# Cross attention fused with its projection: other places for projection, mixes, banks and long pieces

## The edit

The cross queries are stored by batch (`[B, P, 2 * KC, S]`), so that a tile is stored in the pieces of it that belong to one batch, and four heads are loaded as one run. The 24 matmuls of half a tile are placed one by one, over 13 slots, none of them a slot with a mix; they were placed in threes, in 8 slots. The three chunks of a mix stand in one slot. Four banks for scores become three, two for transposes become three, and the copy out stands one slot later. The split of the output weights, and centring, maximum, rounding and copying of a tile, are done in halves. Other offsets move to suit. In the diff, `...` stands for lines left out, mostly counts of semaphores and offsets.

```diff
-    def job(self, dram, high, raw, rest):
+    def job(self, dram, high, raw, rest, pieces=1):
 
         for k in range(KC):
-            self.loaded.append(self.sem(f"{self.name}_loaded{len(self.chunks)}"))
-            self.chunks.append((dram[k * P:(k + 1) * P, :], high[:, k, :], raw[:, k, :], rest[:, k, :]))
+            for piece in range(pieces):
+                cols = slice(piece * D // pieces, (piece + 1) * D // pieces)
+                self.loaded.append(self.sem(f"{self.name}_loaded{len(self.chunks)}"))
+                self.chunks.append((dram[k * P:(k + 1) * P, cols], high[:, k, cols], raw[:, k, cols], rest[:, k, cols]))
...
+def batches_of(t):
+
+    parts, start = [], 0
+    while start < P:
+        b, token = divmod(t * P + start, S)
+        parts.append((b, token, start, min(S - token, P - start)))
+        start += parts[-1][3]
+    return parts
...
-                pool.dma_start(q_out[:, :, ds(at.t * P, P)], as32(qT[:, :, :, :].rearrange("p a m n -> p (a m) n"))).then_inc(out_stored[at], 16)
+                for b, token, start, size in batches_of(at.t):
+                    pool.dma_start(q_out[b, :, :, token:token + size],
+                                   as32(qT[:, :, :, start:start + size].rearrange("p a m n -> p (a m) n"))).then_inc(out_stored[at], 16)
...
+    SCORES = 3
+    TURNED = 3
     TURN_LAG = 12
-    COPY_LAG = 13
+    COPY_LAG = 14
     QUARTER = 2 * QUADS
     HALF_HEADS = H // 2
     HALVES = 2 * B
     ATT = 3
-    MIX_AT = [(23, 25, 26), (22, 23, 24)]
-    PRODUCT_AT = (0, 1, 3, 5, 7, 9, 10, 12)
+    MIX_AT = 24
+    PASSES = 3 * KC
+    HALF_AT = 17
...
-    begin = [H * (ready[t] + 1) + 26 for t in range(TILES)]
-    TURN_X = 47
-    SLOTS = range(begin[-1] + 56)
+    begin = [H * (ready[t] + 1) + 27 for t in range(TILES)]
+    TURN_X = 50
+
+
+    pass_slots = [[o for o in range(HALF_AT * half, HALF_AT * half + 15) if (begin[0] + o - MIX_AT) % QUARTER] for half in range(2)]
+    SLOTS = range(begin[-1] + 58)
...
-                    src = q[part, n % 2 * QUADS:(n % 2 + 1) * QUADS, :, n // 2 * S:(n // 2 + 1) * S].rearrange("m (j d) n -> d (m j) n", d=DH)
-                    sp.dma_start(as32(q_in[n % 2][place * DH:(place + 1) * DH, :, :]), src).then_inc(q_loaded[n % 2], 16)
+                    src = q[n // 2, :, part * KC + n % 2 * HPG:part * KC + (n % 2 + 1) * HPG, :].rearrange("(j d) m n -> d j (m n)", d=DH)
+                    sp.dma_start(as32(q_in[n % 2][place * DH:(place + 1) * DH, :, :, :].rearrange("d j m n -> d j (m n)")), src).then_inc(q_loaded[n % 2], 16)
...
+            def centre(t, half):
+                cols = slice(half * HALF, (half + 1) * HALF)
+                act.wait_ge(minus_done, t + 1)
+                if t > 0:
+                    act.wait_ge(whole_done, 2 * (t - 1) + half + 1)
+                act.activation(centred[:, cols], xsum[t % 2][:, cols], ACT.Identity, bias=minus[:, t:t + 1]).then_inc(centred_done, 1)
+
+            def lift(t, half):
+                cols = slice(half * HALF, (half + 1) * HALF)
+                act.wait_ge(step_inverse, t + 1)
+                act.activation(centred[:, cols], centred[:, cols], ACT.Identity, bias=round_up[:, 0:1], scale=most[:, 3:4]).then_inc(rounded, 1)
+
+            def take_turned(t, half):
+                rows = slice(half * KC // 2, (half + 1) * KC // 2)
+                act.wait_ge(x_turned, t + 1)
+                if t > 0:
+
+                    act.wait_ge(xq_stored, 16 * t)
+                act.activation(result[:, rows, :], turned_x[turn_index["tile", t] % TURNED][:, rows, :], ACT.Copy).then_inc(x_taken, 1)
...
+            def find_most(t, half):
+                cols = slice(half * HALF, (half + 1) * HALF)
+                dve.wait_ge(centred_done, 2 * t + half + 1)
+                dve.tensor_reduce(most[:, half:half + 1], centred[:, cols], AX.X, ALU.max, apply_absolute_value=True).then_inc(most_done, 1)
+
+            def join_most(t):
+                dve.wait_ge(most_done, 2 * (t + 1))
+                dve.tensor_tensor(most[:, 2:3], most[:, 0:1], most[:, 1:2], ALU.max).then_inc(most_joined, 1)
...
-                if h >= QUADS:
-
-                    pe.wait_ge(bias_done, h - QUADS + 1)
-                pe.matmul(score[j][0:S, 0:S2P], q_in[n % 2][:, h % HALF_HEADS, :], k_in[n % 2][:, j, :], start=True, stop=True).then_inc(scored, 1)
+                if h >= SCORES:
+
+                    pe.wait_ge(bias_done, h - SCORES + 1)
+                pe.matmul(score[h % SCORES][0:S, 0:S2P], q_in[n % 2][:, j, h % HALF_HEADS // QUADS, :], k_in[n % 2][:, j, :], start=True, stop=True).then_inc(scored, 1)
...
-                if i >= 2:
-                    kind, before = turns[i - 2]
+                if i >= TURNED:
+                    kind, before = turns[i - TURNED]
                     if kind == "tile":
-                        pe.wait_ge(x_taken, before + 1)
+                        pe.wait_ge(x_taken, 2 * (before + 1))
                     else:
                         pe.wait_ge(act_copied if before % 2 == 0 else dve_copied, before // 2 + 1)
-                return i % 2
+                return i % TURNED
...
-            def project(t, half, k):
-                if k == 0:
+            def project(t, half, step):
+                k, term = divmod(step, 3)
+                if step == 0:
                     if half == 0:
                         pe.wait_ge(rest_taken, parts_until[2 * ready[t] + 1])
                     if 2 * t + half > 0:
 
                         pe.wait_ge(added, 2 * t + half)
-                if t == 0 and half == 0:
-                    pe.wait_ge(split.rest_done, k + 1)
-                cols = slice(half * HALF, (half + 1) * HALF)
-                ins = product(pe, acc[:, :], (att_high[t % ATT][:, k, :], att_rest[t % ATT][:, k, :]), [part[:, k, cols] for part in wo], k == 0, k == KC - 1)
-                if k == KC - 1:
+                if t == 0 and term == 0:
+                    pe.wait_ge(split.rest_done, 2 * k + half + 1)
+                lhs = (att_high, att_high, att_rest)[term][t % ATT]
+                rhs = (wo[0], wo[1], wo[0])[term]
+                ins = pe.matmul(acc[:, :], lhs[:, k, :], rhs[:, k, half * HALF:(half + 1) * HALF], start=step == 0, stop=step == PASSES - 1)
+                if step == PASSES - 1:
                     ins.then_inc(projected, 1)
...
             for s in SLOTS:
                 for half in range(2):
-                    for k in range(KC):
-                        t = tile_at(s, 16 * half + PRODUCT_AT[k])
+                    for step in range(PASSES):
+                        t = tile_at(s, pass_slots[half][step * len(pass_slots[half]) // PASSES])
                         if t is not None:
-                            project(t, half, k)
+                            project(t, half, step)
                 if s + LEAD < HEADS:
                     scores(s + LEAD)
                 if 0 <= s - TURN_LAG < HEADS:
                     turn_p(s - TURN_LAG)
-                for Q in range(HEADS // QUARTER):
+                Q = (s - MIX_AT) // QUARTER
+                if (s - MIX_AT) % QUARTER == 0 and 0 <= Q < HEADS // QUARTER:
                     for c in range(CH):
-                        if s == QUARTER * Q + MIX_AT[Q % 2][c]:
-                            mix(Q, c)
+                        mix(Q, c)
```

More of the change, by code:

```diff
@@ L1059, in output_block @@
         turn_taken = Signal(sem, f"{n}_turn_taken")
-        out_stored = Signal(sem, f"{n}_out_stored", per=1 if query else 2, dma=True)
+        out_stored = Signal(sem, f"{n}_out_stored", per=2, dma=True)
         if query:
@@ L1373, in fused_cross_block @@
         mem, psum = memory(nc, ctx)
-        q_in = [mem(f"x_q{i}", [3 * DH, HALF_HEADS, S], F32R) for i in range(2)]
+        q_in = [mem(f"x_q{i}", [3 * DH, QUADS, HPG, S], F32R) for i in range(2)]
         k_in = [mem(f"x_k{i}", [3 * DH, QUADS, S2P], F32R) for i in range(2)]
@@ L1393, in fused_cross_block @@
         split = WeightSplitInPlace(sem, "x_w")
-        split.job(woT, wo[0], wo_raw, wo_rest)
+        split.job(woT, wo[0], wo_raw, wo_rest, pieces=2)
         att_high = [mem(f"x_att{i}_high", [P, KC, P], F32R) for i in range(ATT)]
@@ L1404, in fused_cross_block @@
         centred = mem("x_centred", [P, D], F32)
-        most = mem("x_most", [P, 2], F32)
+        most = mem("x_most", [P, 4], F32)
         step = mem("x_step", [P, TILES], F32)
@@ L1409, in fused_cross_block @@
         result = mem("x_xqT", [P, KC, P], BF16)
[L1411 to L1415, removed]
+        score = [psum(f"x_score{i}", [P, HALF]) for i in range(SCORES)]
+        with ExitStack() as given_up:
+            turned_p = [given_up.enter_context(nc.psum_tensor(f"x_turned_p{i}", [P, QUADS, P], F32)) for i in range(TURNED)]
+        turned_x = [psum(f"x_turned_x{i}", [P, KC, P], BF16) for i in range(TURNED)]
         mixed = psum("x_mixed", [P, QUADS, P])
@@ L1430, in fused_cross_block @@
```

(82 more changed lines are left out.)

## What the kernel has to compute

```python
x = x + attn(layernorm(x))                      # 32 heads of 32, causal, ALiBi
x = x + cross(layernorm(x), context, mask)      # below
x = x + ffn(layernorm(x))                       # 8-bit fake-quantized gated FFN

# cross: 32 query heads of 32, 8 groups of keys and values
query, key, value = q @ w_q.T, k @ w_k.T, v @ w_v.T
scores = einsum('bghnd,bgsd->bghns', query, key) / 32 ** 0.5
scores = where(mask, scores, finfo.min)
out = einsum('bghns,bgsd->bghnd', softmax(scores), value)
return out.transpose(0, 3, 1, 2, 4).reshape(b, n, 1024) @ w_out.T
```

## Where the time went without the edit

| | |
|---|---|
| time, median of 3 runs | 2669.11 us (2663.01 to 2669.41) |
| profiled execution, its time | 2663.95 us |
| its span | 2662.2 us |
| TensorE busy | 2389.3 us (90%) |
| VectorE busy | 1480.6 us (56%) |
| ScalarE busy | 1143.5 us (43%) |
| GpSimd busy | 763.8 us (29%) |
| first and last score of the cross stage start at | 1553.6 and 2162.4 us |
| first matmul of the feed-forward stage starts at | 2215.5 us |

### Profiler output for the unedited kernel

One profiled execution on the slowest core, in us unless ns is written; L12 is line 12 of the kernel. 1 busy time (PEld: TensorE's weight loads), 2 busy tenths in 40 slices (PEclk: granted clock), 3 DMA queues, 4 the chain that ended last, 5 costly groups with the idle time before them and its releaser, 6 DMA issues. The chain is left out here.

```text
span 2662.2 us, 43214 instructions
## 1 busy us (share of the span) xinstructions
PE 2389.3 (90%) x15596; PEld 1781.6 (67%) x15596; DVE 1480.6 (56%) x3691; ACT 1143.5 (43%) x3015; POOL 763.8 (29%) x862
## 2 busy tenths in 40 slices
PE   7978886967799999979999948999999996999998
PEld 6866665755688888867888836777767773444444
DVE  5646654443566655544233247787778763555554
ACT  2103233333455655553111147787778752222221
POOL 2342321000234333320000035555555531222221
PEclk9998987988899999989999968999989997999999
DMA  5537877996644444434333273344544436111110
GB/s 191 189 148 260 224 213 241 225 247 172 200 147 155 150 163 141 142 129 175 119 114 105 82 185 70 94 115 115 139 95 114 116 122 247 40 40 41 59 40 32
DMA packets 185494, 372.59 MB, mean 140 GB/s; under 512 B 84288, under 2 KB 119872, under 8 KB 176736
## 3 DMA queue, kind: packets, MB, share of 16 engines
q1 hardware_dynamic: 170032, 337.99, 42.7%
q10 hardware_dynamic: 11456, 17.33, 2.1%
q0 software_dynamic: 3808, 14.68, 1.9%
HBM read 249.75 MB, written 120.20 MB: 139 GB/s over the span
## 5 line engine op out<-in xcount | busy, mean ns | idle before, releaser
L1524 ACT ACTIVATE x_prob<-x_prob,x_least 112x375 f32<-112x375 f32 x512 | 307.2, 602 | 44.4 <-DVE x_least L1592 39.6
L1703 PE MATMUL x_turned_p<-x_ident,x_prob 112*125 112x112 f32 x1536 | 263.9, 283 | 30.3 <-DVE x_probT L1513 12.6
L1703 PEld LDWEIGHTS x_turned_p<-x_ident,x_prob 112*125 112x125 f32 x1536 | 247.8, 199 | 63.2 <-issue 35.7
L1592 DVE CUSTOM_DVE_ANT_0 x_prob<-x_score,x_hide 112x375 f32<-112x375 f32 x512 | 264.6, 544 | 12.1 <-issue 12.1
L769 ACT ACTIVATE s_prob<-s_biased,s_least 112x112 f32<-112x112 f32 x512 | 193.2, 379 | 157.8 <-DVE s_least L876 155.4
L1685 PE MATMUL x_score<-x_k,x_q 96*112 96x376 f32 x512 | 205.2, 405 | 31.9 <-DMA x_ident<-in_ident 19.5
L834 POOL TENSOR_TENSOR s_scaled<-s_prob,s_inverse 112x448 f32<-112x448 f32 x128 | 136.3, 1065 | 315.4 <-PE s_turned_p L959 254.0
L1574 POOL TENSOR_SCALAR x_prob<-x_prob,x_inverse 112x375 f32<-112x375 f32 x384 | 226.1, 606 | 0.0
L1978 POOL TENSOR_TENSOR f_h<-f_gated,f_upped 128x512 f32<-128x512 f32 x84 | 98.9, 1177 | 367.5 <-ACT f_gated L1960 366.2
L1572 POOL TENSOR_TENSOR x_prob<-x_prob,x_inverse 112x375 f32<-112x375 f32 x128 | 103.9, 811 | 303.2 <-DVE x_inverse L1597 303.1
L1513 DVE COPY x_probT<-x_turned_p 125x336 f32<-125x336 f32 x256 | 127.0, 496 | 74.6 <-PE x_turned_p L1703 74.5
(11 more groups left out here) (217 smaller groups left out, 6109.3 us busy)
## 6 DMA issues: line engine op xcount, KB each, us to landing
s_ctx<-in_ctxT SPq DMA_DIRECT2D x16, 1504.0 KB, 6.5
x_q<-cross_q SPq DMA_DIRECT2D x96, 224.0 KB, 5.0
x_k<-cross_kT SPq DMA_DIRECT2D x96, 188.0 KB, 3.4
x_parts<-q_x_parts SPq DMA_DIRECT2D x14, 1024.0 KB, 5.5
k_x_parts<-x_parts SPq DMA_DIRECT2D x14, 1024.0 KB, 13.1
k_inner_raw<-in_w_inner SPq DMA_DIRECT2D x14, 1024.0 KB, 8.9
v_x_parts<-x_parts SPq DMA_DIRECT2D x14, 1024.0 KB, 11.8
cross_q<-c_qT_parts POOLq DMA_DIRECT2D x14, 1024.0 KB, 6.0
```

The source lines that it names most:

```text
L1524: act.activation(tile, tile, ACT.Exp, bias=least[u % RING][:, j:j + 1], scale=-1.0, accum_out=total[u % RING][:, j:j + 1]).then_inc(exp_do ...
L1592: dve.tensor_tensor_reduce(out=prob[u % RING][:, j, :], in0=score[j][0:S, 0:S2], in1=hide[:, :], scale=-SCALE, scalar=-NEG, op0=ALU.add, o ...
L1703: ins = pe.transpose(turned_p[bank][0:SC, c, 0:S], prob[u % RING][:, j, c * SC:(c + 1) * SC], ident[0:S, 0:S])
```

## A guess before measuring

TensorE was taken to bound the cross stage, its matmul count unchanged. Terms of minus 19, minus 9, plus 5, plus 3 and minus 3 gave minus 23 us from 2669 us; with a little left for freed waits, 2648 us, range 2625 to 2672.

## Measured

Change in run time: -1.7%.

| | before | changed |
|---|---|---|
| time, median of 4 runs | 2666.06 us | 2618.59 us (2610.96 to 2626.93) |
| ratio | | 0.9828, 95% interval 0.9802 to 0.9853 |
| span of the profiled execution | 2662.2 us | 2625.2 us |
| first score to last score of the cross stage | 608.8 us | 565.3 us |
| last score to first feed-forward matmul | 53.1 us | 51.7 us |

The change is 47.5 us faster, about twice the forecast gain of 21 us, and outside the forecast range. Other stages begin some microseconds earlier or later from one execution to the next, with the same code (the first projection of stage "c" started at 1192.9 us before and at 1197.4 us after).

A forecast was written before the change was run, and what follows sets the result against it.

The forecast's parts named there:

- Banks: TensorE's idle time ahead of the transposes: a third transpose bank and later copies return about two thirds of 29.5 us, minus 19 us.
- The term of 5 us for the score banks: Scores get three banks instead of four; their weight loads already wait 17.1 us for VectorE, so 5 us are added.
- Joins of the mix: Mix in one piece on TensorE: two of three joins go, 128 at an estimated 0.07 us each, minus 9 us.
- The rest: Small ScalarE and VectorE instructions, shorter query stores and a later last tile add 3 us; longer query loads return 3 us.
- The strongest way to the other side: VectorE holds TensorE at every mix and half tile, the 17.1 us triple, about 2690 us; chance of slower 0.14.

## Looking back

### Why the prediction was wrong

The main cause of the gain is the third bank for transposes, with the copies one slot later and one score bank fewer: put alone into the kernel before, these made the cross stage 41.0 us shorter and the kernel 36 us faster (2663.92 to 2627.82 us). The three were not taken apart. The second cause is the mix in one piece: alone it gave 19.6 us of the stage, 21 us of the kernel. Both together gave 66.3 us of the stage and 68 us of the kernel (2670.94 to 2602.45 us). The rest of the change took about 21 to 23 us of the stage back.

The direction and the place were right: TensorE bounds the stage, and the gain came from its idle time and from time inside its busy time. The sum, 21 us where 47.5 us were measured, failed in three of its terms.

- Banks, forecast at 19 us won for the third transpose bank and 5 us lost for three score banks instead of four, 14 us net. Measured: 41.0 us of the stage. The step that failed is the forecast that two thirds of 29.5 us come back, where 29.5 us is the idle time that TensorE shows ahead of the transposes: it took the idle time in the profile for all that TensorE loses. That idle time fell by 22.1 us (30.3 to 8.2), which is near the term, and all of TensorE's idle time between the first and the last score by 19.2 us. The other 21.8 us are less busy time for the same matmuls. Of these, 11.2 us came after the 128th score, at a granted clock of 0.99 in both kernels. A matmul's busy record runs on after the next could have started (three transposes: 0.48 us busy, 0.25 us to the next start), so a wait of up to about 0.2 us can hide below it; and ScalarE and VectorE together waited 45.5 us in 200 for transposes before and 2.1 us with the third bank. That hidden waits make up the 11.2 us is argued from this, not shown. The remaining 10.6 us came before the 128th score, where the granted clock was 0.78 before and 0.84 with the banks; how much of them is the clock stays open. The term of 5 us for the score banks was not seen as idle time either: with the banks alone the weight loads of the scores waited 25.5 us for VectorE instead of 17.1, but TensorE's idle time ahead of the scores for VectorE rose only from 4.5 to 5.4 us.
- Joins of the mix (the step between it and the matmuls next to it), forecast at an estimated 0.07 us each, 9 us in all. By starts in the timeline one mix saves 0.61 us, 39 us over 64 mixes; 0.3 us for each of two joins. The forecast's own rows gave 0.14 us behind a third of a mix (0.52 us to the next start, 0.38 us for one of its matmuls), and it took half of that without a reason; 0.29 us for two such joins were measured. It also left out the transposes ahead of the mix, which take 0.41 us to the start of a mix and 0.25 us to that of a projection. Measured alone it was 19.6 us of the stage, since with two banks the idle time ahead of the transposes rose from 30.3 to 47.8 us.
- The rest (even placing, halves, offsets, query runs), forecast at 3 us lost and 3 us won. Measured, it lost about 21 to 23 us of the stage: 28 us after the 128th score, with 5.5 us won before it. The forecast expected halves and even placing to help; but the new offsets brought three waits that come about once for each tile, 29.4 us of idle time: for the copy of the turned tile (11.5 us, 6.7 before), for a bank ahead of its transposes (8.5 us) and for the addition of half a tile (9.4 us, 0.9 before), where the second half of a tile is added in the same slot in which the next tile's first matmul waits for it. With more room at these three places alone the changed kernel became 31 us faster (2622.87 to 2591.99 us), and 2.8 of the 29.4 us were left. With the matmuls in threes again it was not slower, so no gain of their even placing is shown.

The strongest way to the other side was that VectorE, with one score bank fewer and an addition only one slot behind the last matmul of a half, holds TensorE, and that the 17.1 us that weight loads of scores wait for VectorE triple. It did not come: these waits were 6.6 us in the changed kernel, and TensorE's idle time ahead of scores for VectorE fell from 4.5 to 1.9 us. The addition did hold TensorE, for 9.4 us, but not for its one slot: with the matmuls in threes the last of them stands a slot or two earlier, and the wait was 12.2 us. Nor does the price of about 2690 us follow from the tripling: two more times 17.1 us on top of 2648 us give 2682 us.

Left open: what the halved pieces and the query runs are worth by themselves. They were not run apart. The one wait for queries that the trace shows was 7.9 us before and 5.0 us in the changed kernel, and 9.7 us in the two kernels that have the banks but the old query runs.

### What to carry to other kernels

Where two engines hand tiles to each other through a ring, look at the waits in both directions: if each waits for the other, a deeper ring can win more than the idle time that the bounding engine shows (here 41.0 us, of which 19.2 were idle), since short waits can hide under the busy records of pipelined matmuls. Price a piece of matmul work by the distance between starts, with its neighbours on both sides, not by busy durations; small matmuls of another shape belong together. And after the ring is deepened, look at the work that comes once for each tile, and count the slots between a result and the next piece of work that waits for it, across the border to the next tile too: more room at three such places was worth 31 us here. The Trainium skill, page "Perfetto Trace Analysis", section Matmuls, advises rotating independent groups of matmuls through different PSUM banks, so that emptying one overlaps with filling the next; here the step from two to three banks in such a rotation, with copies one slot later, was worth 41.0 us of the stage.

### What the runs showed of the hardware that was not expected

- Three transposes (112 rows and 125 columns of weights) take 0.25 us to the start of a projection or a score and 0.41 us to that of a mix with 32 columns of weights. Twenty-four mix instructions in a row take 1.27 us, three rows of eight 3 x 0.52 us.
- A faster list of TensorE alone made its idle time grow: the mix in one piece took its idle time ahead of transposes from 30.3 to 47.8 us, and 19.6 of some 39 us arrived.
- Up to the 128th score the mean granted clock was 0.78 before and 0.84 with the banks alone, in both after a stretch in which TensorE stood still (19.5 and 19.9 us until the first score). After it, the clock was 0.99 in both.
